# A recommender's interaction tower on one core: the loop's step put in another order

## The chip, the core and the metric

The kernel runs on one core of a Trainium2 chip. The core has TensorE (PE), VectorE (DVE), ScalarE (ACT), GpSimd (POOL) and SyncE (SP), each with an instruction stream of its own; they meet through semaphores. DMAs are issued by SP (plain ones) and by GpSimd (gathers). The metric is the device time of one execution in microseconds; lower is better.

## What is computed

For 2048 samples, 26 embedding rows of 128 numbers are looked up and put beside a dense row. The 351 products of all pairs of the 27 rows, and the dense row, go through a small network.

```
e = stack([tbl_f[ids[:, f]] for f in range(26)], axis=1)        # (2048, 26, 128)
combined = concatenate([dense[:, None, :], e], axis=1)          # (2048, 27, 128)
pairs = einsum('bnd,bmd->bnm', combined, combined)[:, TRIU_I, TRIU_J]
h = concatenate([dense, pairs, dense], axis=1)                  # 607 wide
h = maximum(h @ W_top1 + b_top1, 0)                             # 512
h = maximum(h @ W_top2 + b_top2, 0)                             # 256
y = h @ W_top3
```

## The kernel before

The batch is cut into 16 tiles of 128 samples; a step takes two tiles, its two sides, so there are 8 steps: the first and the last are written out, the six between are a hardware loop.

*Rows.* Eight small tables ("hot", 1000 or 1250 rows) lie in SBUF, split into a high and a low part. Their rows are fetched by one-hot matmuls: VectorE compares the step's ids, broadcast to all partitions (`ids_wide`), with row numbers (`onehots`, L665, L676; 66 instructions a step, three buffers), and TensorE multiplies table by one-hot (`hot_table`, L337, L349; 132 matmuls a step). One-hots of step i+1 are made during step i. The other 18 tables are "cold": GpSimd gathers 128 rows of each by an indirect DMA (`gather`, L312, L317; 18 for a side) into `rows[side]`, which has one buffer a side, in five groups of up to four slots. The indices come by a small load from SP for every tile (`load_ids`, L251). Slot 0 holds the dense rows (`load_dense`).

*Features.* `transpose_group` (L357, L365) turns a group's slots into one of three PSUM banks `bankT`; ScalarE or VectorE copies it to `featT` (`copy_group`, L547, L553; which engine, for side 0, says `on_scalar`, L96; side 1 is all ScalarE's). `copy_hot` (L568, L575) does so for the hot rows.

*Products.* `products` (L368, L380) makes the 27x27 gram of each sample by small matmuls, 256 instructions a side, into the one PSUM tile `gram`, in four parts. `triangle` (L690) has VectorE transpose 32x32 blocks and copy the triangle to `pairs`; `transpose_pairs` (L385) turns it into `bankZ`; `pairs_high` (L579) and `pairs_low` (L704) split it.

*Network.* `layer1` (L399), `layer2` (L453), `layer3` (L464) work on both sides at once, each product in three matmuls of high and low parts (L395 to L397); `hidden1`, `split_hidden1`, `hidden2` and `result` follow them on ScalarE and VectorE.

*Order.* Everything is ordered by hand, by the order of each engine's stream. In step i, TensorE (L488) transposes side 0, does `layer1` of step i-1 in between the parts of side 0's gram, transposes four groups of side 1, does `layer2` of step i-1 around `transpose_pairs(i, 0)` and the last group, then the two halves of side 1's gram with hot tables 0 and 1 between, `layer3` of step i-1, the other hot tables, and `transpose_pairs(i, 1)` amid them. So the network runs one step behind. VectorE (L726) makes one-hots 0 to 2 and splits hid1 ahead of `triangle(i, 0)`, one-hot 3 after `pairs_low(i, 0)`, the rest after `triangle(i, 1)`. SP (L286) loads in each trip: `ids_wide(i+1)`, once all one-hots made in step i-1 are done; then for each side the indices, once that side's rows of step i are gathered, and the dense rows, once group 0 is transposed. GpSimd (L325) gathers a side of step i+1 once its indices are there and the last group of that side of step i is transposed. The last step runs the network of steps 6 and 7, the latter partly under side 1's triangle (`layer1_early`, L425).

Of the kernel before, what the change touches and what calls it, by code (L numbers as in the profile page):

```python
# [4 lines left out]
P = 128  # L5
# [29 lines left out]
def dlrm_tower(nc, cold_ids, hot_ids, dense, cold, hot, w_dense, w_pairs, b1, w2, b2, w3, out):  # L35
# [11 lines left out]
    B, D = dense.shape  # L47
# [48 lines left out]
    def on_scalar(q):  # L96


        return q % 2 == 0

    ctx = ExitStack()
    with ctx:
# [9 lines left out]
        idx = [sb(f"idx{s}", [P, NC - 1], int32) for s in range(SIDES)]  # L112
# [4 lines left out]
        pairs = sb("pairs", [P, PLACES])  # L117
# [21 lines left out]
        stages = sb("stages", [P, max(sum(widths), B)])  # L139
        y_row = stages[0:1, 0:B]  # L140
        places = [stages[:, 0:widths[0]], stages[:, widths[0]:sum(widths)], hid1_whole[:, :, :].rearrange("p m b -> p (m b)"),
# [3 lines left out]
        gram = ctx.enter_context(nc.psum_tensor("gram", [P, S, S], fp32))  # L145
        bankZ = pb("bankZ")
        bankH = [pb(f"bankH{k}") for k in range(2)]

        idx_loaded = [sem(f"idx_loaded{s}") for s in range(SIDES)]
        gathers_begun = sem("gathers_begun")  # L150
# [32 lines left out]
        last1_full = sem("last1_full")  # L183
        last1_whole = sem("last1_whole")
        last1_high = sem("last1_high")
        last1_ready = sem("last1_ready")
        last2_full = sem("last2_full")
        last2_ready = sem("last2_ready")
# [3 lines left out]
        ids_t = cold_ids.rearrange("(t p) f -> t p f", p=P)  # L192
# [38 lines left out]
        def last_hidden1_bank(m):  # L231

            return (*bankH, *bankT[1:])[m]

        def last_hidden1_at(m):
            return last_hidden1_bank(m)[:, 0:SB]

        def hidden2_at(m):
            return bankH[0][:, m * SB:(m + 1) * SB]

        def last_hidden2_at(m):
            return (bankH[0], bankZ)[m][:, 0:SB]
# [7 lines left out]
        def _(sp):  # L250
            def load_ids(i, side):  # L251
                t = i * SIDES + side
                sp.dma_start(idx[side][:, :], ids_t[bass.ds(t, 1), :, :].rearrange("a p f -> p (a f)"))\
                  .then_inc(idx_loaded[side], 16)

# [16 lines left out]
            load_ids(0, 0)  # L272
# [5 lines left out]
            load_whole(1)  # L278
            load_dense(0, 0)
            load_ids(0, 1)  # L280
# [24 lines left out]
        def _(pool):  # L305
# [6 lines left out]
            def gather(i, side):  # L312
                for q, group in enumerate(GROUPS):
                    for slot in group:
                        if slot:
                            f = slot - 1
                            nc.gpsimd.indirect_dma_start(  # L317
                                rows[side][:, slot, :], None, cold[f][:, :],
                                bass.IndirectOffsetOnAxis(ap=idx[side][:, f:f + 1], axis=0),
                            ).then_inc(rows_loaded[side][q], 16)  # L320

            for side in range(SIDES):
                pool.wait_ge(idx_loaded[side], 16)
                gather(0, side)
            with pool.Fori(1, STEPS) as i:  # L325
                for side in range(SIDES):
                    pool.wait_ge(idx_loaded[side], i * 16 + 16)

                    k, count = filled(i - 1, side, len(GROUPS) - 1)
                    pool.wait_ge(bankT_full[k], count)  # L330

                    nc.gpsimd.sem_inc(gathers_begun, 1)
                    gather(i, side)

        @block.tensor
        def _(pe):
# [31 lines left out]
            def products(i, side, part):  # L368


                if part == 0:

                    upto = VISITS.index(("T", side, len(GROUPS) - 1))
                    for k in range(NT):
                        pe.wait_ge(bankT_free[k], i * per_step[k] + (before_loop[k] + BANK[:upto + 1].count(k)))
                x = featT[side]
                for g in range(part * S // 4, (part + 1) * S // 4):
                    for a in range(P // S):
                        at = (a * S + g) * N
                        last = nc.tensor.matmul(gram[a * S:(a + 1) * S, g, 0:N - 1], x[:, at:at + S],  # L380
                                                x[:, at + 1:at + N], start=True, stop=True)
                if part == 3:
                    last.then_inc(gram_full, 1)
# [15 lines left out]
            def layer1(i, m):  # L399
# [5 lines left out]
                if m == M1 // 2:  # L405
                    pe.wait_ge(y_taken, i + 1)
# [7 lines left out]

            EARLY = (0, 1)

            def last_bank_free(i, m):
                if m == 1:
                    pe.wait_ge(y_taken, i + 1)
# [16 lines left out]
            def layer1_late(i, m):  # L436

                w = slice(m * P, (m + 1) * P)
                if m == 0:
                    pe.wait_ge(pairsT_ready, i * SIDES + SIDES)  # L440
# [391 lines left out]
```

## Time and profile before

| | |
|---|---|
| median of 3 executions (lowest, highest) | 461.99 us (460.21, 462.63) |
| the profiled execution's own span | 721.1 us |
| PE matmul busy | 370.9 us (51%) |
| POOL busy | 276.9 us (38%) |
| DVE busy | 247.9 us (34%) |
| ACT busy | 145.0 us (20%) |
| mean granted TensorE clock | 0.723 of full |

The profile is of one execution that was recorded; its span is far longer than the times of the executions that were not. Times in a timeline count from the start of the span. Busy time of PE is from a matmul's start to its modelled end, and matmuls overlap. A wait is the idle time of an engine ahead of an instruction; behind the arrow stands what ended it, where "issue" means nothing that the profile shows. The granted clock is 1.0 at 2.4 GHz and 0.5 at 1.2 GHz.

### The profile page before, as it was taken

The numbers are of one execution on the slowest core, as the hardware profiler recorded it, in microseconds if no ns is written. First come the engines' busy times: TensorE is split into PE (matmuls) and PEld (weight loads), VectorE is DVE, ScalarE is ACT, GpSimd is POOL, SyncE is SP. The second block draws the span as 40 slices with busy tenths as digits, with TensorE's granted clock in tenths as the row PEclk, the third lists the DMA queues.
The fourth block names the chain that finished last, engine by engine and source line by source line (L and its number), as shares of the span: only waits on it lengthen the run. The fifth ranks groups of instructions, "written<-read, shape, count | busy, mean of one in ns | idle before, by whom it ended". The sixth has DMA issues, their size and how long they took to land.

```text
span 721.1 us, 14317 instructions
## 1 busy us (share of the span) xinstructions
PE 370.9 (51%) x6130; PEld 335.2 (46%) x6130; DVE 247.9 (34%) x788; ACT 145.0 (20%) x213; POOL 276.9 (38%) x295
## 2 busy tenths in 40 slices
PE   2054523294361994129730595308950198313997
PEld 1054412194351893029630495207950197303986
DVE  2364505073320537007440266104370072600742
ACT  1021502022030132002500043000430025100352
POOL 6470174501726007730277104770067400773000
PEclk9565755598565797559955698557975599655999
DMA  4545711103211021210212034220222104210000
GB/s 89 141 129 168 80 51 35 42 9 65 51 27 52 2 63 51 52 32 8 69 51 55 15 34 58 52 54 0 57 50 54 36 0 66 54 51 25 0 4 2
DMA packets 31484, 34.89 MB, mean 48 GB/s; under 512 B 7850, under 2 KB 26340, under 8 KB 31460
## 3 DMA queue, kind: packets, MB, share of 16 engines
q1 hardware_dynamic: 22244, 15.66, 11.6%
q0 software_dynamic: 9216, 18.89, 10.2%
q8 instruction: 18, 0.29, 0.2%
q14 instruction: 6, 0.04, 0.0%
HBM read 34.52 MB, written 0.01 MB: 48 GB/s over the span
## 4 chain that ended last, share of the span: by engine, by line
PE 37%; issue 35%; DMA 8%; another core or an unknown queue 8%; ACT 5%; SPq 3%; DVE 3%; ACTq 0%; DVEq 0%
PE bankT L349 16%; PE gram L380 10%; ACT featT L553 4%; DMA stages<-in_tbl 3%; SPq L270 3%; DMA square<-in_tbl 3%; PE bankH L395 3%; PE bankH L396 2%; PE bankH L397 2%; DMA ids_wide<-in_hot_ids 2%; PE bankT L365 2%; DVE onehot L676 2%; PE bankH L467 1%; SPq L276 1%
## 5 line engine op out<-in xcount | busy, mean ns | idle before, releaser
L317 POOL DMA_INDIRECT rows<-in_tbl,idx x288 | 276.1, 959 | 378.9 <-DMA idx<-in_cold_ids 234.1
L676 DVE TENSOR_SCALAR onehot<-ids_wide,row_no 125x256 fp32r<-125x256 int32 x528 | 150.6, 361 | 331.5 <-PE bankT L349 268.8
L380 PE MATMUL gram<-featT 128*32 128x26 f32 x4096 | 77.2, 204 | 234.8 <-issue 217.3
L380 PEld LDWEIGHTS gram<-featT 128*32 128x32 f32 x4096 | 61.2, 120 | 252.4 <-issue 246.1
L349 PE MATMUL bankT<-onehot,table_high 125*128 125x256 f32 x528 | 147.4, 313 | 50.7 <-DVE table_low L662 42.7
L349 PE MATMUL bankT<-onehot,table_low 125*128 125x256 f32 x528 | 142.5, 304 | 0.0
L349 PEld LDWEIGHTS bankT<-onehot,table_high 125*128 125x128 f32 x528 | 113.2, 214 | 55.6 <-DVE table_low L662 30.0
L349 PEld LDWEIGHTS bankT<-onehot,table_low 125*128 125x128 f32 x528 | 113.5, 215 | 0.0
L553 ACT COPY featT<-bankT 128x512 f32<-128x512 f32 (+1 forms) x64 | 67.2, 1164 | 71.8 <-remote 49.9
L365 PE MATMUL bankT<-ident,rows 128*128 128x128 f32 x304 | 48.5, 302 | 28.2 <-ACT featT L553 23.3
L575 ACT COPY featT<-bankT 128x256 f32<-128x256 f32 x64 | 38.4, 718 | 88.9 <-PE bankT L349 88.9
L365 PEld LDWEIGHTS bankT<-ident,rows 128*128 128x128 f32 x304 | 37.9, 155 | 34.5 <-issue 30.9
L395 PE MATMUL bankH<-hid_high,w_high 128*128 128x256 f32 x60 | 23.2, 386 | 34.1 <-DVE hid_low L716 34.1
L395 PEld LDWEIGHTS bankH<-hid_high,w_high 128*128 128x128 f32 x60 | 15.9, 265 | 35.2 <-DVE hid_low L716 35.2
L595 ACT ACTIVATE hid<-bankH,b2s 128x256 f32<-128x256 f32 x14 | 5.9, 471 | 129.1 <-remote 105.7
L553 DVE COPY featT<-bankT 128x512 f32<-128x512 f32 x16 | 19.1, 1194 | 35.6 <-PE bankT L365 35.6
L693 DVE STREAM_TRANSPOSE square<-gram 128x832 f32<-128x832 f32 x16 | 16.7, 1043 | 41.9 <-remote 23.5
L396 PE MATMUL bankH<-pairsT_low,wp_high 128*128 128x256 f32 (+1 forms) x96 | 27.7, 289 | 0.0
L395 PE MATMUL bankH<-pairsT_high,wp_high 128*128 128x256 f32 (+1 forms) x96 | 27.7, 289 | 0.0
L397 PE MATMUL bankH<-pairsT_high,wp_low 128*128 128x256 f32 (+1 forms) x96 | 27.7, 288 | 0.0
L601 ACT COPY stages<-bankH 1x256 f32 (+1 forms) x7 | 2.5, 362 | 117.4 <-PE bankH L467 117.4
L588 ACT ACTIVATE hid_whole<-bankH,b1s 128x256 f32<-128x256 f32 x28 | 11.8, 472 | 52.4 <-PE bankH L397 33.7
(76 smaller groups left out, 312.0 us busy)
## 6 DMA issues: line engine op xcount, KB each, us to landing
ids_wide<-in_hot_ids SPq DMA_DIRECT2D x7, 1024.0 KB
rows<-in_tbl,idx POOLq DMA_INDIRECT x288
stages<-in_tbl SPq DMA_DIRECT2D x3, 500.0 KB
rows<-in_dense SPq DMA_DIRECT2D x16, 64.0 KB, 11.6
hid_whole<-in_tbl SPq DMA_DIRECT2D x2, 500.0 KB
square<-in_tbl SPq DMA_DIRECT2D x2, 500.0 KB
ids_wide<-in_hot_ids SPq DMA_DIRECT2D x1, 896.0 KB
stages<-in_tbl SPq DMA_DIRECT2D x1, 625.0 KB
```

Source lines behind the costliest of these rows:

```text
L270: sp.dma_start(view, source).then_inc(staged[place], 16)
L317: nc.gpsimd.indirect_dma_start(rows[side][:, slot, :], None, cold[f][:, :], bass.IndirectOffsetOnAxis(ap=idx[side][:, f:f + 1], axis=0),). ...
L349: last = nc.tensor.matmul(o, table[h][x][0:R, c, :], onehot[h % OH][0:R, c, :], start=c == x == 0, stop=c == CH[h] - 1 and x == 1)
L365: last = nc.tensor.transpose(bankT[k][:, n * P:(n + 1) * P], rows[side][:, slot, :], ident[:, :])
L380: last = nc.tensor.matmul(gram[a * S:(a + 1) * S, g, 0:N - 1], x[:, at:at + S], x[:, at + 1:at + N], start=True, stop=True)
L395: nc.tensor.matmul(o, weight[0], value[0], start=start, stop=False)
L396: nc.tensor.matmul(o, weight[0], value[1], start=False, stop=False)
L397: return nc.tensor.matmul(o, weight[1], value[0], start=False, stop=stop)
L553: copy(dst, src).then_inc(bankT_free[k], 1)
L575: last = nc.scalar.copy(by_sample(side)[:, :, first:first + len(lot)].rearrange("p b n -> p n b"), src[:, :, side, :])
L676: last = nc.vector.tensor_scalar(onehot[h % OH][0:R, c, :], ids_wide[0:R, h, :], row_no[0:R, c:c + 1], None, ALU.is_equal)
L693: nc.vector.transpose(square[:, :, :], gram[:, :, 0:N - 1].rearrange("p g j -> p j g"))\
```

## The change

- The indices of all tiles lie in one buffer, loaded by two DMAs in the prologue; SP loads none in the loop.
- GpSimd's stream is written out for all 8 steps. It waits for each group to be transposed and then gathers that group for the next step.
- SP waits for the first group of each side and loads the dense rows, then loads `ids_wide`.
- TensorE's step is: ten groups of transposes; the grams of sides 0 and 1, undivided; both `transpose_pairs`; `layer1` to `layer3` of this step, with hot tables 0 and 1 before `layer2`, 2 and 3 after it, 4 to 7 after `layer3`. The gram of side 1 lies in the two banks of `bankH` (so `products` of side 1 waits for `y_taken`), and `triangle` of side 1 waits for `bankZ_full` of side 0, as `pairs` has one buffer.
- `on_scalar` now alternates for both sides, so VectorE copies five of the ten groups and ScalarE five.
- VectorE's step is: copies, `triangle` 0, dense parts, `triangle` 1, `pairs_low` of both, one-hots 0 to 2, `split_hidden1`, one-hots 3 to 7.
- The dense weights are split in the prologue, and TensorE waits for all splits and the small loads there. The loop takes steps 0 to 6; the special code for the network's last step is gone.
- `pairs` lies in the tile `stages`.

The first `step` below is TensorE's, the second VectorE's.

```diff
-    def on_scalar(q):
-        return q % 2 == 0
+    def on_scalar(side, q):
+        return (q + side) % 2 == 0
...
+        gram = [t[:, :].rearrange("p (g j) -> p g j", j=S) for t in (gram_first, bankH_both)]
...
-            load_ids(0, 0)
+            sp.dma_start(idx[:, 0, :], cold_ids[:, 0, :]).then_inc(first_idx_loaded, 16)
...
             load_whole(1)
+            sp.dma_start(idx[:, 1:TILES, :], cold_ids[:, 1:TILES, :]).then_inc(idx_loaded, 16)
             load_dense(0, 0)
-            load_ids(0, 1)
...
             with sp.Fori(0, STEPS - 1) as i:
-                sp.wait_ge(onehot_ready, (i + 1) * HOT)
-                load_ids_wide(i + 1)
-                for side in range(SIDES):
-                    for q, group in enumerate(GROUPS):
-                        gathered = len([slot for slot in group if slot])
-                        sp.wait_ge(rows_loaded[side][q], i * (16 * gathered) + 16 * gathered)
-                    load_ids(i + 1, side)
+                for side in range(SIDES):
                     k, count = filled(i, side, 0)
                     sp.wait_ge(bankT_full[k], count)
                     load_dense(i + 1, side)
+                sp.wait_ge(onehot_ready, (i + 1) * HOT)
+                load_ids_wide(i + 1)
...
+            for i in range(STEPS):
+                for side in range(SIDES):
...
+                    for q in range(len(GROUPS)):
+                        if i > 0:
+                            k, count = filled(i - 1, side, q)
+                            pool.wait_ge(bankT_full[k], count)
+                        gather_group(i, side, q)
...
+            def products(i, side):
...
+                if side:
+                    pe.wait_ge(y_taken, i + 1)
...
+            def step(i, last=False):
+                for side in range(SIDES):
+                    for q in range(len(GROUPS)):
+                        transpose_group(i, side, q)
+                for side in range(SIDES):
+                    products(i, side)
+                for side in range(SIDES):
+                    transpose_pairs(i, side)
+                for m in range(M1):
+                    layer1(i, m)
+                if not last:
+                    hot_rows(i, 0)
+                for m in range(M2):
+                    layer2(i, m)
+                if not last:
+                    hot_rows(i, 1)
+                layer3(i)
+                if not last:
+                    for m in range(2, len(LOTS)):
+                        hot_rows(i, m)
...
             def triangle(i, side):
                 dve.wait_ge(gram_full, i * SIDES + (side + 1))
+                if side:
+                    dve.wait_ge(bankZ_full, i * SIDES + side)
...
+            def step(i, last=False):
+                for side in range(SIDES):
+                    for q in range(len(GROUPS)):
+                        if not on_scalar(side, q):
+                            copy_group(i, dve, nc.vector.tensor_copy, side, q)
                 triangle(i, 0)
                 for side in range(SIDES):
                     dense_parts_of(i, side)
+                triangle(i, 1)
+                for side in range(SIDES):
+                    pairs_low(i, side)
+                if not last:
+                    for h in range(OH):
+                        onehots(i, h)
+                split_hidden1(i)
+                if not last:
+                    for h in range(OH, HOT):
+                        onehots(i, h)
```

## Rows read from the trace of the kernel before

**Rows 1.** The first line of the page.
```profile
span 721.1 us, 14317 instructions
```

**Rows 2.** Waits: engine, line <- what ended it: us in total, times, longest.
```profile
POOL rows L317 <- DMA idx<-in_cold_ids: 234.1, 8, 39.9
PE gram L380 <- issue: 217.3, 146, 8.3
```

**Rows 3.** Timeline of PE, steps 3 and 4: start, us, what, [idle before <-releaser].
```profile
406.15 1.50 PE L380 MATMUL gram<-featT 128*32 128x26 f32 x92 [0.45 <-issue]
...
410.56 1.29 PE L380 MATMUL gram<-featT 128*32 128x26 f32 x128
...
427.26 1.04 PE L365 MATMUL bankT<-ident,rows 128*128 128x128 f32 x8
...
429.70 0.98 PE L365 MATMUL bankT<-ident,rows 128*128 128x128 f32 x7 [0.29 <-ACT featT L553]
...
448.45 0.58 PE L395 MATMUL bankH<-hid_high,w_high 128*128 128x256 f32 x1 [6.86 <-DVE hid_low L716]
448.83 0.41 PE L396 MATMUL bankH<-hid_low,w_high 128*128 128x256 f32 x1
...
452.05 0.85 PE L365 MATMUL bankT<-ident,rows 128*128 128x128 f32 x3
...
454.08 0.28 PE L396 MATMUL bankH<-hid_low,w_high 128*128 128x256 f32 x1
...
457.94 0.53 PE L380 MATMUL gram<-featT 128*32 128x26 f32 x20 [3.11 <-ACT featT L553]
...
463.13 0.20 PE L380 MATMUL gram<-featT 128*32 128x26 f32 x1 [1.20 <-issue]
```

**Rows 4.** Timeline of POOL, first and last of a step's 36 gathers.
```profile
440.41 1.03 POOL L317 DMA_INDIRECT rows<-in_tbl,idx  x1 [39.93 <-DMA idx<-in_cold_ids]
...
484.52 0.95 POOL L317 DMA_INDIRECT rows<-in_tbl,idx  x1 [0.30 <-issue]
```

**Rows 5.** Timeline of ACT, the copy of group 4, side 1.
```profile
456.79 0.91 ACT L553 COPY featT<-bankT 128x384 f32<-128x384 f32 x1 [4.01 <-remote]
```

**Rows 6.** Timeline of SP's DMA issues at the end of a step.
```profile
424.10 0.38 SPq L262 DMA_DIRECT2D ids_wide<-in_hot_ids  x1
...
428.03 0.33 SPq L258 DMA_DIRECT2D rows<-in_dense  x1
428.70 2.38 SPq L253 DMA_DIRECT2D idx<-in_cold_ids  x1
```

**Rows 7.** Timeline of DVE, the same step.
```profile
417.53 6.40 DVE L676 TENSOR_SCALAR onehot<-ids_wide,row_no 125x256 fp32r<-125x256 int32 x24 [0.74 <-PE bankT L349]
...
439.48 7.85 DVE L676 TENSOR_SCALAR onehot<-ids_wide,row_no 125x256 fp32r<-125x256 int32 x26 [7.87 <-DMA ids_wide<-in_hot_ids]
...
449.38 1.04 DVE L693 STREAM_TRANSPOSE square<-gram 128x832 f32<-128x832 f32 x1
450.45 0.84 DVE L699 COPY pairs<-square 128x104 f32<-128x104 f32 x8
...
452.80 0.56 DVE L707 TENSOR_TENSOR pairsT_low<-bankZ,pairsT_high 128x384 fp32r<-128x384 f32 x1 [0.24 <-issue]
```

**Rows 8.** Timelines of SP, PE, DVE, POOL: prologue's end, step 0.
```profile
69.47 0.39 SPq L262 DMA_DIRECT2D ids_wide<-in_hot_ids  x1
...
77.99 1.27 PE L365 MATMUL bankT<-ident,rows 128*128 128x128 f32 x8
...
85.88 2.34 DVE L676 TENSOR_SCALAR onehot<-ids_wide,row_no 125x256 fp32r<-125x256 int32 x8 [1.53 <-DMA ids_wide<-in_hot_ids]
...
86.91 0.94 POOL L317 DMA_INDIRECT rows<-in_tbl,idx  x1 [31.36 <-DMA idx<-in_cold_ids]
```

**Rows 9.** Timelines of DVE and PE, the last one-hots and the last step.
```profile
675.82 4.02 DVE L676 TENSOR_SCALAR onehot<-ids_wide,row_no 125x256 fp32r<-125x256 int32 x15
...
704.76 1.05 PE L380 MATMUL gram<-featT 128*32 128x26 f32 x102 [2.10 <-issue]
```

More of the change, by code:

```diff
@@ L110, in sem @@
             return ctx.enter_context(nc.semaphore(name))
-        idx = [sb(f"idx{s}", [P, NC - 1], int32) for s in range(SIDES)]
+        idx = sb("idx", [P, TILES, NC - 1], int32)
         rows = [sb(f"rows{s}", [P, NC, D]) for s in range(SIDES)]
@@ L250, in _ @@
         def _(sp):
[L251 to L254, printed above, removed]
             def load_dense(i, side):
@@ L539, in _ @@
                 hot_rows(-1, m)
-            step(0, first=True)
             pe.wait_ge(split_ready, WHOLES)
             pe.wait_ge(small_loaded, 3 * 16)
-            with pe.Fori(1, STEPS - 1) as i:
+            with pe.Fori(0, STEPS - 1) as i:
                 step(i)
@@ L633, in _ @@
                     copied = (h - AHEAD) // PER_VISIT + 1
-            for n in range(HOT, WHOLES - 1):
+            for n in range(HOT, WHOLES):
                 high(n)
@@ L638, in _ @@
             act.wait_ge(small_loaded, 3 * 16)
-            step(0, first=True)
-            with act.Fori(1, STEPS - 1) as i:
+            with act.Fori(0, STEPS - 1) as i:
                 step(i)
             step(STEPS - 1, last=True)
-            for m in range(M1):
-                act.wait_ge(last1_full, m + 1)
-                nc.scalar.activation(hid1_whole[:, m, :], last_hidden1_at(m), ACT.Relu, bias=b1s[:, m:m + 1])\
-                  .then_inc(last1_whole, 1)
-            for m in range(M2):
-                act.wait_ge(last2_full, m + 1)
-                nc.scalar.activation(hid2[:, m, :], last_hidden2_at(m), ACT.Relu, bias=b2s[:, m:m + 1])\
-                  .then_inc(last2_ready, 1)
-            act.wait_ge(bankH_full[1], STEPS * 2 - 1)
-            nc.scalar.copy(y_row[:, (STEPS - 1) * SB:B], bankH[1][0:1, 0:SB]).then_inc(y_taken, 1)
         @block.vector
@@ L724, in dense_weights_low, with step @@
                 low(WHOLES - 1)
-            def step(i, first=False, last=False):
-                def make(*which):
-                    if not last:
-                        for h in which:
-                            onehots(i, h)
-                for q in range(len(GROUPS)):
-                    if not on_scalar(q):
-                        copy_group(i, dve, nc.vector.tensor_copy, 0, q)
-                if first:
-                    dense_weights_low()
-                    make(0)
-                else:
-                    make(*range(OH))
-                    split_hidden1(i - 1)
+            def step(i, last=False):
+                for side in range(SIDES):
+                    for q in range(len(GROUPS)):
+                        if not on_scalar(side, q):
+                            copy_group(i, dve, nc.vector.tensor_copy, side, q)
                 triangle(i, 0)
@@ L744, in step @@
                     dense_parts_of(i, side)
-                pairs_low(i, 0)
-                if first:
-                    make(*range(1, OH))
-                make(OH)
                 triangle(i, 1)
-                make(*range(OH + 1, HOT))
-                pairs_low(i, 1)
+                for side in range(SIDES):
+                    pairs_low(i, side)
+                if not last:
+                    for h in range(OH):
+                        onehots(i, h)
+                split_hidden1(i)
+                if not last:
+                    for h in range(OH, HOT):
+                        onehots(i, h)
             for side in range(SIDES):
@@ L763, in _ @@
                 low(n)
[L764 to L765 removed]
+            dense_weights_low()
+            with dve.Fori(0, STEPS - 1) as i:
                 step(i)
             step(STEPS - 1, last=True)
[L768 to L773 removed]
 N_TABLES = 26
@@ L813 @@
     arrays = {
-        "cold_ids": ids[:, cold], "hot_ids": ids[:, hot].T, "dense": dense,
+        "cold_ids": ids[:, cold].reshape(-1, P, len(cold)).transpose(1, 0, 2), "hot_ids": ids[:, hot].T, "dense": dense,
         **{f"tbl_{f}": tables[f] for f in range(N_TABLES)},
```

202 lines of the change are left out of this document (37 added, 165 removed).

## The prediction

> **What bounds the kernel now.** I read the page's head first [rows 1]: the profiled execution spans 721.1 us, the unprofiled ones have a median of 461.99 us. So 259 us of the span are not there in a plain execution, and the first question is which. The table of waits [rows 2] answers it: before the gram matmuls TensorE idles 217.3 us for "issue", a wait for nothing that the profile shows. The timeline of one step [rows 3] shows when: 128 gram matmuls take 1.29 us at 410.56, while no gather is issued (GpSimd waits until 440.41), but from 457.94 they come one by one, 1.2 to 2.6 us apart, for as long as GpSimd issues gathers [rows 4], and ScalarE gets what TensorE finished in that stretch late (the copy of group 4, transposed at 452.05, starts at 456.79) [rows 5]. Since 217 us of it would make up most of the 259, I take this stall for something that the recording adds, and rebuild a step without it.
>
> Which chain sets the step then? From one load of `ids_wide` to the next (the first at 424.10) [rows 6]. Step by step, with nothing but recorded durations: issue to landing, 424.10 to 439.48, 15.4; the one-hots of tables 0 to 2, 26 instructions, 7.85 [rows 7]; the splits of hid1, up to the triangle at 449.38, 2.1 [rows 7]; from there the end of layer 2's first block, `transpose_pairs` and group 4, to 452.9 in [rows 3], 3.5; layer 2's second block, 1.9; half a gram, 1.29; hot table 0, 16 matmuls at 0.12, 1.9; one-hot 3, 8 at 0.302, 2.4; triangle, 1.04 + 0.84, 1.9; one-hots 4 to 7, 32 at 0.302, 9.7; handoffs 0.5. Sum 48.4 us. The 0.302 is 7.85/26, while gathers run; without them the same instruction takes 6.40/24 = 0.267 [rows 7].
>
> The rival bound is GpSimd: 36 gathers a step, the first at 440.41 and the last at 484.52, so one in 1.26 us at most [rows 4]; the first starts a little late behind VectorE's work, I take 1.25, 45.0 us. It waits for `idx`, which is queued behind `ids_wide` (POOL's 39.93 us, 234.1 in all) [rows 2, 4]. In the rebuilt step it has 3.4 us to spare.
>
> **The sum for before.** The last one-hots of the prologue end at 69.5, where SP issues `ids_wide` [rows 8]. Step 0: that load lands at 85.88, then 66 one-hots at 0.302, 19.9, two triangles 3.8, dense parts and waits 2.4: 112.0, so 42.5. Six steps of 48.4 are 290.4. From the last one-hot, 675.82 + 4.02 = 679.8, to 721.1 are 41.3, less the stall of 2.10 before the gram at 704.76 [rows 9]: 39.2. Together 69.5 + 42.5 + 290.4 + 39.2 = 441.6. The median is 20.4 above it. I carry these 20.4 unchanged to the kernel after; they hold what lies around the span, and whatever my sum leaves out.
>
> The Trainium skill ("Runtime: NRT & Kernel Launch", section on the preamble/postamble breakdown) puts some 15 us around every launch. No run here shows it; by it 5 us of the 20.4 would be stalls in the steps. Nothing of the sum rests on that.
>
> **The change, part by part.**
> *idx loaded once.* Sixteen loads of 9 KB go, two come, 0.14 MB in the prologue. GpSimd no longer waits for SP. Removes the 16 us of the landing from its chain. Cost: it goes ahead of the table loads in the queue. `ids_wide` takes 15.4 us for 1 MB [rows 6, 7], so 0.14 MB are 2 us on the tables; 0 if the queue has room. I take 1.
> *Refill by group.* GpSimd waits for each of five groups instead of for the last: the 18 gathers of a side start after its first group, some 3 us sooner (the first is transposed by 428, the last at 430.7) [rows 3]. Behind each wait all later gathers are queued. The work stays 36 gathers of 1.25. It gains only if GpSimd bounds.
> *dense weights in the prologue.* DVE's sum and split and ScalarE's cast come ahead of the first transposes, and TensorE waits for all splits and the small loads there. Before, all of this lay between the transposes' start at 77.99 and the one-hots at 85.88 [rows 8], beside 3.4 us of copies: bounds 0 and 4.5 us. I take 1.5, two instructions of 512 columns and a handoff, like the low part of 384 columns in 0.56 [rows 7].
> *ids_wide moved.* SP asks for it behind both dense loads, so behind the first transposed group of side 1, and no longer at the end of the one-hots. Its landing is again in the step's chain.
> *One-hots moved.* All 66 now follow `pairs_low` of side 1, so none is made under the grams.
> *Pipelining removed.* The network uses this step's pairs; TensorE waits between gram 1 and layer 1 for triangle 1, transposes, cast and low part, with nothing to do. The second gram has its own PSUM (bankH), freed by `y_taken` long before: cost nothing. DVE's triangle 1 waits for `bankZ_full` of side 0, which comes while DVE makes the dense parts: nothing.
>
> **The step after.** From the first transpose of side 0. Five groups took 3.4 us (427.26 to 430.7) [rows 3], ten take 6.9, as the copies, 1.1 to 1.2 each, are shared by two engines. Side 1's first group is done at 4.0. SP issues the dense load and, 0.7 later, `ids_wide` (the gap of 428.03 to 428.70) [rows 6]: 4.9. Landing 15.4, and 1.0 for the dense rows ahead of it: 21.3. Meanwhile: two grams, 4 x 1.29, to 12.1; triangle 1 after triangle 0 and the dense parts to 14.8; transposes 0.5, cast 0.5, low 0.56 [rows 7], handoffs: `pairs_low` ends at 16.8. So the one-hots wait for the load, 4.5 us later. From 21.3 DVE sets the rest: 26 x 0.302 = 7.9, splits 2.2, 40 x 0.302 = 12.1, then hot table 7 on TensorE, 1.9, handoffs 0.4: 45.8. TensorE alone needs transposes 6.9 + 1, grams 5.2, gap 4.7, layer 1 48 x 0.12 = 5.8, hot tables 132 x 0.12 = 15.8, layer 2 2.9, layer 3 1.0: 43.3; GpSimd 45.0. Three chains within 2.5 us: 45.8 a step against 48.4, 2.6 less. Bounds: 45.0 by GpSimd; 50 if the load under gathers lands later, which before pays too.
>
> **The end.** After the last step's `pairs_low` at 16.8: layer 1 5.8, plus 2.6 for the lower clock after the gap; ReLU 0.84, splits 1.1, 18 matmuls 2.2, ReLU 0.84, layer 3 1.0, copy and store 2.2, handoffs 1.0: 34.4 from the first transpose. Cover is gone here: before, the first half of layer 1 lay beside the triangle.
>
> Sum: 78.0 [rows 8] + 2.5 (1 for idx, 1.5 for the dense weights) + 7 x 45.8 + 34.4 = 435.5, plus 20.4: **456 us**, 1.3% less.
>
> **The clock.** In this trace the granted clock is 1.2 GHz after a wait: after 6.86 us of waiting at 448.45 a matmul of 256 columns lasts 0.41 us (448.83), one at 454.08 0.28, the 2.4 GHz level [rows 3]; they start 0.21 and 0.12 apart, and 5.5 us pass between. The change adds a gap of 4.7 us to every step. In the forecast it costs nothing inside the steps, as layer 1 ends (22.6, or 25.2) under the wait for the load and DVE's one-hots.
> The Trainium skill ("TensorE: Matmul & The Clock Gate", section on HAM oscillation) warns that a wait in every trip of a loop makes TensorE start each one at the half clock, and so speaks against this change. By it the second rival is right.
>
> **The rivals.**
> 1. *GpSimd bounds both kernels.* For: 45.0 is 3.4 below the old chain, and in a plain execution gathers run beside VectorE's work all the time. If a gather costs 1.34, both have steps of 48.3 and the pipelining lost costs only the tail. GpSimd's gathers for step 1 begin at about 80 instead of 86.91 [rows 8], -7; the stretch from the last landing to the end grows from about 20 to 27.5, +7. Time 461. In this case the refill by group does not do what its name says. Against: nothing shows a gather above 1.25 in the steps.
> 2. *TensorE bounds after the change: slower.* Its place is the chain of 43.3, its point 45.8, so 2.5 us more decide. Half clock after the gap for 5.5 us: 2.7. Grams at the lower clock (92 in 1.50 at 406.15, 16 ns against 10) [rows 3]: 3.1. Together 49.1, 3.3 above the forecast, 23 us in seven steps: 479. If part of the stall of [rows 3] is real, both grams now stand under gathers and pay twice. Against: the grams follow ten groups of transposes, and in the last step such a stretch stayed at the high clock.
> 3. *More is gained.* If most of the 20.4 are stalls between group 4, the gram and the hot tables, up to 2.9 a step, only before has these in its chain; after hides 2.5 of them. Time 440.
>
> **Chances.** Forecast 0.50, rival 1 0.18, rival 2 0.25, rival 3 0.07. A measurement of this kernel can tell about 0.5% (2.3 us) from no change. Of the forecast's own range, 445 to 462, 0.03 falls in that band: faster 0.54, same 0.21, slower 0.25. The range over all goes from rival 3 to rival 2, 440 to 479, and leaves out what lies beyond either.
>
> **What would show it.** In the profile after: the one-hots' wait ends at `ids_wide`, 20 us or more after the step's first transpose (right), or at `pairs_low` (the load is hidden, rival 1 or 2). POOL's wait for `idx` is gone and its first gather of a step follows the first group. The profiled step again has the stall, now in both grams, over the 45 us of gathers: about 82 a step, a span near 700. The clock in layer 1 decides rival 2: 0.21 a matmul there and in the hot tables. Wrong would be a prologue over 5 us longer, or one-hots much slower than 0.302.

## The result and the profile after

Slower, not faster. The changed kernel takes 472.17 us (median of four, 470.77 to 472.24) against 461.1 for the kernel before beside it (459.14 to 462.63): ratio 1.0226, with a 95% interval of 1.0183 to 1.0270. The forecast was 456, from 440 to 479.

The page of the kernel after: its first line, the rows of the engines, the granted clock in 40 slices, and the queue that carries instructions (packets, MB, share).

```profile
span 470.4 us, 14167 instructions
...
PE 345.7 (73%) x6112; PEld 311.7 (66%) x6112; DVE 286.3 (61%) x808; ACT 123.3 (26%) x189; POOL 275.4 (59%) x295
...
PEclk9999677855999799979998899889988999899659
...
q8 instruction: 12, 0.20, 0.2%
```

The profiled execution took 472.24 us, so 1.8 us lie around its span of 470.4. That alone contradicts the 20.4 us that I carried from sum to median, and the 721.1 us of [rows 1] are nowhere to be seen.

Its waits, the lines that answer to [rows 2] and the two that the change made:

```profile
POOL rows L290 <- PE bankT L337: 55.2, 7, 21.2
...
DVE onehot L544 <- DMA ids_wide<-in_hot_ids: 22.2, 8, 9.6
...
PE gram L351 <- issue: 15.7, 2, 13.3
...
POOL rows L290 <- DMA idx<-in_cold_ids: 9.1, 2, 7.7
...
PE bankH L351 <- issue: 7.3, 5, 2.1
```

The wait for `idx` has gone out of the loop, as the change says. TensorE's wait for nothing ahead of the grams is 15.7 us instead of 217.3, but nearly all of it is one piece of 13.3. The timeline of TensorE in step 0 has it, and step 4 shows a step without it:

```profile
83.74 2.54 PE L351 MATMUL gram<-featT 128*32 128x26 f32 x169
99.59 1.65 PE L351 MATMUL gram<-featT 128*32 128x26 f32 x87 [13.31 <-issue]
...
103.44 2.22 PE L351 MATMUL bankH<-featT 128*32 128x26 f32 x128 [1.39 <-issue]
107.44 1.48 PE L351 MATMUL bankH<-featT 128*32 128x26 f32 x89 [1.78 <-issue]
...
284.28 1.04 PE L337 MATMUL bankT<-ident,rows 128*128 128x128 f32 x8
...
291.05 3.92 PE L351 MATMUL gram<-featT 128*32 128x26 f32 x256
295.10 3.84 PE L351 MATMUL bankH<-featT 128*32 128x26 f32 x256
...
304.26 0.58 PE L365 MATMUL bankH<-denseT_high,wd_high 128*128 128x256 f32 x1 [1.16 <-DVE pairsT_low L577]
304.64 0.41 PE L366 MATMUL bankH<-denseT_low,wd_high 128*128 128x256 f32 x1
```

The same step in windows (the stretch, its length in us, busy time and instructions of PE, PEld, DVE, ACT and POOL, granted clock, DMA share, GB/s): transposes, grams, gap, the first part of layer 1, its rest with layer 2's first matmuls.

```profile
284.28:291.05 6.77, 5.47 (x41) 3.97 (x39) 4.64 (x4) 5.87 (x7) 4.68 (x5) 1.00 0.20 58
291.05:299.00 7.95, 7.11 (x514) 5.91 (x514) 4.05 (x14) 0.63 (x1) 5.82 (x8) 1.00 0.90 83
299.00:304.26 5.26, 1.30 (x7) 0.69 (x7) 3.07 (x11) 0.96 (x2) 4.04 (x5) 0.80 1.02 79
304.26:309.00 4.74, 4.74 (x22) 4.74 (x23) 3.23 (x11) 0.00 (x0) 3.52 (x5) 0.50 0.57 189
309.00:315.00 6.00, 6.00 (x53) 6.00 (x52) 5.97 (x19) 1.68 (x4) 4.66 (x5) 1.00 0.21 55
```

TensorE is busy or between two of its own instructions nearly all of the step; only the gap of 5.3 us is a wait, and behind it layer 1 runs at 1.2 GHz for 4.7 us. VectorE still waits for `ids_wide`, but only 1.7 us:

```profile
256.03 0.56 DVE L577 TENSOR_TENSOR pairsT_low<-bankZ,pairsT_high 128x384 fp32r<-128x384 f32 x1 [1.57 <-ACT pairsT_high L467]
258.27 8.04 DVE L544 TENSOR_SCALAR onehot<-ids_wide,row_no 125x256 fp32r<-125x256 int32 x26 [1.69 <-DMA ids_wide<-in_hot_ids]
```

**Where the time went.** I cut both traces at the first transpose of each step. For before I use the recorded execution of the first experiment below, as the one of [rows 1] can't be compared.

| stretch | before, us | after, us | difference |
|---|---|---|---|
| to the first transpose | 76.72 | 76.58 | -0.1 |
| step 0 | 40.55 | 64.97 | +24.4 |
| steps 1 to 6 | 299.68 (49.95 each) | 285.91 (47.65 each) | -13.8 |
| last step | 38.55 | 42.94 | +4.4 |
| span | 455.5 | 470.4 | +14.9 |

So the steady step did become faster by about what I forecast (2.3 against 2.6 us), and the first and the last step took more than that back. The two first steps don't hold the same work: before, step 0 has no network in it (the network runs one step behind), so part of its 24.4 us is work that the other stretches of before hold. The experiments ask why the rest is there.

### The profile page after: what moved, and what is told of

Same layout as the page of the kernel before. It is cut to its first block, busy times and chain, and to the rows that moved or that the text cites. A ratio compares the mean times of both kernels' runs of the same rounds, so it can differ in the third digit from the quotient of the medians.

```text
span 470.4 us, 14167 instructions
## 1 busy us (share of the span) xinstructions
PE 345.7 (73%) x6112; PEld 311.7 (66%) x6112; DVE 286.3 (61%) x808; ACT 123.3 (26%) x189; POOL 275.4 (59%) x295
## 4 chain that ended last, share of the span: by engine, by line
PE 62%; DMA 12%; DVE 9%; issue 8%; ACT 7%; SPq 2%; ACTq 0%; DVEq 0%
PE bankT L321 24%; DMA stages<-in_tbl 9%; PE bankH L365 7%; PE bankH L351 6%; PE bankH L366 6%; PE gram L351 6%; PE bankH L367 6%; ACT featT L439 4%; PE bankT L337 4%; DMA square<-in_tbl 3%; PE bankZ L360 3%; DVE featT L439 2%; DVE square L563 2%; DVE pairsT_low L577 2%; PE bankH L397 2%
## 5 line engine op out<-in xcount | busy, mean ns | idle before, releaser
L439 DVE COPY featT<-bankT 128x512 f32<-128x512 f32 (+1 forms) x40 | 44.6, 1133 | 40.1 <-PE bankT L337 39.5
L439 ACT COPY featT<-bankT 128x512 f32<-128x512 f32 (+1 forms) x40 | 44.5, 1157 | 7.3 <-PE bankT L337 7.0
L351 PE MATMUL gram<-featT 128*32 128x26 f32 x2048 | 28.2, 197 | 18.1 <-issue 15.7
L351 PEld LDWEIGHTS gram<-featT 128*32 128x32 f32 x2048 | 23.6, 111 | 23.1 <-issue 23.0
L351 PE MATMUL bankH<-featT 128*32 128x26 f32 x2048 | 29.6, 204 | 10.1 <-issue 7.3
L351 PEld LDWEIGHTS bankH<-featT 128*32 128x32 f32 x2048 | 25.2, 120 | 14.4 <-issue 13.6
L365 PE MATMUL bankH<-pairsT_high,wp_high 128*128 128x256 f32 x96 | 32.3, 337 | 0.0
L366 PE MATMUL bankH<-pairsT_low,wp_high 128*128 128x256 f32 x96 | 32.0, 334 | 0.0
L367 PE MATMUL bankH<-pairsT_high,wp_low 128*128 128x256 f32 x96 | 31.9, 332 | 0.0
L360 PE MATMUL bankZ<-ident,stages 128*128 128x128 f32 x48 | 12.1, 378 | 22.4 <-DVE pairsT_low L577 22.4
## 6 DMA issues: line engine op xcount, KB each, us to landing
ids_wide<-in_hot_ids SPq DMA_DIRECT2D x7, 1024.0 KB, 16.4
```

What stands on the lines that cost most here:

```text
L351: last = nc.tensor.matmul(gram[side][a * S:(a + 1) * S, g, 0:N - 1], x[:, at:at + S], x[:, at + 1:at + N], start=True, stop=True)
L360: last = nc.tensor.transpose(bankZ[:, c * P:(c + 1) * P], pairs[:, c * P:(c + 1) * P], ident[:, :])
L365: nc.tensor.matmul(o, weight[0], value[0], start=start, stop=False)
L366: nc.tensor.matmul(o, weight[0], value[1], start=False, stop=False)
L367: return nc.tensor.matmul(o, weight[1], value[0], start=False, stop=stop)
L439: copy(dst, src).then_inc(bankT_free[k], 1)
```

## The experiments

**1. The kernel before, once more.** No edit. Theory A says that the 217 us of TensorE's wait belong to that one recording.

> The kernel before, once more, for a trace whose span belongs to the measured time. The trace of the kernel after spans 470.4 us in an execution of 472.24 us, so only 1.8 us lie around a span, and the 20.4 us that the prediction carried as a remainder are not there. Theory A (what the 721.1 us trace added is the stall before the gram matmuls, and the step of before is longer than the 48.4 us that I rebuilt): a span near 459 us, steps of about 50 us from one ids_wide load to the next, gram stalls only where code runs for the first time. Theory B (the stall under gathers is real): the span is again near 720 us.

457.36 us, span 455.5. Its page and waits:

```profile
span 455.5 us, 14317 instructions
```
```profile
DVE onehot L676 <- DMA ids_wide<-in_hot_ids: 71.4, 9, 10.2
POOL rows L317 <- DMA idx<-in_cold_ids: 65.2, 9, 31.0
...
PE bankH L395 <- DVE hid_low L716: 32.3, 5, 6.7
PE gram L380 <- issue: 15.7, 3, 8.7
```

The wait ahead of the gram is 15.7 instead of 217.3 us. Theory A holds: the stall of [rows 3] isn't in a plain execution. Three pieces remain, and all three lie where TensorE runs a piece of code for the first time: step 0 (4.74), the first trip of the loop (8.74), and the last step (2.23), which is written out.

**2. The gather side of the change alone,** in the old order: indices loaded once, GpSimd written out, refill group by group.

```diff
-    sp.dma_start(idx[side][:, :], ids_t[bass.ds(t, 1), :, :].rearrange("a p f -> p (a f)"))
+    sp.dma_start(idx[:, 1:TILES, :], cold_ids[:, 1:TILES, :]).then_inc(idx_loaded, 16)
...
-                    k, count = filled(i - 1, side, len(GROUPS) - 1)
-                    pool.wait_ge(bankT_full[k], count)
-                    gather(i, side)
+                    for q in range(len(GROUPS)):
+                        if i > 0:
+                            k, count = filled(i - 1, side, q)
+                            pool.wait_ge(bankT_full[k], count)
+                        gather_group(i, side, q)
```

> The order of before on TensorE, VectorE and ScalarE, with the gather side of the change alone: indices loaded once, GpSimd written out and refilling group by group. SP keeps ids_wide first. If the kernel before is bound by the chain from ids_wide over the one-hots and TensorE, as predicted: 461 within 2 us. If GpSimd's late start behind idx bounds it: 5 to 20 us faster. If the written-out GpSimd stream costs fetches: slower.

455.4 us, ratio 0.997, interval 0.9928 to 1.0013: no difference that can be told. VectorE's wait for `ids_wide` stays at 72.1 us. So GpSimd doesn't bound before; that the load of the ids does is what the sixth run tests.

**3. The changed kernel written out,** its loops on TensorE, ScalarE and VectorE replaced by seven copies. Theory C: what stalls the grams is the fetching of instructions that an engine hasn't run yet.

```diff
-            with pe.Fori(0, STEPS - 1) as i:
+            for i in range(STEPS - 1):
```

> The kernel after with steps 0 to 6 written out on TensorE, ScalarE and VectorE instead of looped. Theory C (the 13.3 + 1.4 + 1.8 us for issue before the grams of step 0 are TensorE waiting for its instructions, as the code runs for the first time): every step stalls like step 0 or the last one, 6 to 17 us in each of steps 1 to 6, time 510 to 570 us. Theory D (it is something else of step 0, such as contention with the prologue's DMAs): steps 1 to 6 stay at 47.7 us, time 472 us.

576.44 us, a little more than the 510 to 570 expected, span 574.4: 64.9 us for each of steps 1 to 6 instead of 47.65. From its page the instruction queue, four times the packets of the looped kernel:

```profile
q8 instruction: 48, 0.79, 0.6%
```

and its waits and TensorE's timeline in step 2:

```profile
PE gram L351 <- issue: 97.2, 8, 14.7
PE bankH L351 <- issue: 26.9, 16, 2.3
```
```profile
229.35 1.74 PE L351 MATMUL gram<-featT 128*32 128x26 f32 x96 [12.31 <-issue]
...
233.30 1.95 PE L351 MATMUL bankH<-featT 128*32 128x26 f32 x128 [1.74 <-issue]
...
236.75 1.74 PE L351 MATMUL bankH<-featT 128*32 128x26 f32 x97 [1.50 <-issue]
```

Now every step has the stall of step 0. A packet carries 0.79 MB / 48 = 16.5 KB, and the waits come 128 small matmuls (with their 128 weight loads) apart. The counts fit TensorE: six more copies of the step bring 36 more packets, six a copy, and a step holds 767 matmuls and 766 weight loads, six times 256 instructions but for three. Theory C holds. What it leaves open is why the first wait of a written-out step is 12.3 to 14.7 us and the next two 1.2 to 2.0.

**4. The load of the ids first in SP's trip,** as the kernel before has it.

```diff
             with sp.Fori(0, STEPS - 1) as i:
+                sp.wait_ge(onehot_ready, (i + 1) * HOT)
+                load_ids_wide(i + 1)
                 for side in range(SIDES):
                     k, count = filled(i, side, 0)
                     sp.wait_ge(bankT_full[k], count)
                     load_dense(i + 1, side)
-                sp.wait_ge(onehot_ready, (i + 1) * HOT)
-                load_ids_wide(i + 1)
```

> The kernel after with SP loading ids_wide at the start of its trip, as before, instead of behind both dense loads. Theory E (TensorE bounds the step of 47.7 us; VectorE's wait for ids_wide of 1.6 us is covered, since TensorE does not wait for a one-hot): 472 us, no change. The prediction's own theory (the landing of ids_wide starts the chain of the step): 1.6 us a step, about 460 us.

467.89 us, ratio 1.0251, interval 1.0153 to 1.0350, against 1.0226 for the changed kernel: no gain that can be told. In the loop it trades one wait for another: the steps alternate between 47.5 and up to 54.5 us, as TensorE's transposes now wait for gathered rows, whose transfers run beside the load.

```profile
PE bankT L336 <- DMA rows<-in_tbl,idx: 13.5, 3, 6.7
```

But in step 0 it did what I hadn't looked for. SP's timeline, then TensorE's:

```profile
66.29 0.39 SPq L241 DMA_DIRECT2D ids_wide<-in_hot_ids  x1
```
```profile
83.07 2.50 PE L350 MATMUL gram<-featT 128*32 128x26 f32 x169
86.91 1.17 PE L350 MATMUL gram<-featT 128*32 128x26 f32 x87 [1.34 <-issue]
```

The stall of 13.31 us behind the 169th matmul is 1.34, and step 0 takes 52.8 us instead of 64.97.

**5. The gathers held back.** Theory F: the fetch waits behind the gathers for step 1, which the change starts earlier. GpSimd holds them until both grams of step 0 are done.

```diff
+                        if i == 1 and side == 0 and q == 0:
+                            pool.wait_ge(gram_full, 2)
```

> The kernel after, with GpSimd's first refill (for step 1) held until both grams of step 0 are done. Theory C (TensorE waits for its own instructions in the first pass through the loop's code; 12 fetches of 16 KB against 48 without a loop): the stall before the grams of step 0 stays at 13 to 17 us. Theory F (it is the gathers that hold TensorE's fetches up): the stall falls to under 5 us. Step 1 comes late in both cases, as its gathers start about 30 us later.

484.48 us, and the stall stays, although GpSimd issues nothing until 105.26:

```profile
105.26 0.94 POOL L290 DMA_INDIRECT rows<-in_tbl,idx  x1 [49.05 <-PE bankH L353]
```
```profile
96.52 1.39 PE L353 MATMUL gram<-featT 128*32 128x26 f32 x87 [11.98 <-issue]
```

Theory F falls.

The same run shows something else. Its first 169 gram matmuls, with no gather issued, take 1.62 us, 9.6 ns each; in the kernel after, under gathers, the same 169 take 2.54 us, 15.0 ns each, at the same granted clock of 1.00.

```profile
82.92 1.62 PE L353 MATMUL gram<-featT 128*32 128x26 f32 x169
```

The last step of the kernel after, where the gathers are over, has the lower price too: 158 in 1.54 us at 434.42.

**6. The old order with its own bound taken out.** The second kernel, with `ids_wide` loaded in two parts: tables 0 to 2 of the step after next as soon as their one-hots are made, tables 3 to 7 after the last one-hot.

```diff
-                load_ids_wide(i + 1)
+                load_ids_wide(i + 1, 1)
...
+                if more:
+                    sp.wait_ge(onehot_ready, (i + 1) * HOT + OH)
+                    load_ids_wide(i + 2, 0)
```

> The order of before with the gather side of the change, and ids_wide loaded in two parts: tables 0 to 2 right after their one-hots, a step ahead, tables 3 to 7 after the last one-hot. If the landing of ids_wide (16.6 us, VectorE's wait of some 10 us in each step) holds the step of before at 50.1 us: steps of 45 to 47 us, where GpSimd's 45.0 ends it, and 430 to 440 us, below both kernels. If something else holds it: 455 us.

415.99 us, ratio 0.9075, interval 0.9017 to 0.9133: far faster than both kernels, and below the 430 to 440 expected. Its waits:

```profile
POOL rows L314 <- PE bankT L361: 18.4, 2, 18.1
PE gram L376 <- issue: 13.1, 4, 6.0
DVE onehot L674 <- DMA ids_wide<-in_hot_ids: 12.9, 2, 8.2
```

The wait for the ids falls from 72.1 to 12.9 us, all of it in the prologue, and GpSimd, once it refills at 73.46, hardly waits again: 252 gathers of 1.25 us are 315 of the 414.5. So the landing of the ids was the bound of the kernel before, and the gathers are next.

**7. The clock's share.** The changed kernel with 28 extra matmuls in the gap ahead of layer 1, whose output is overwritten unread.

```diff
                 for side in range(SIDES):
                     transpose_pairs(i, side)
+                    for _ in range((20, 8)[side]):
+                        nc.tensor.matmul(bankT[0][:, 0:SB], wd[0][:, 0:P], wd[1][:, 0:SB], start=True, stop=True)
```

> The kernel after with 28 matmuls of 256 columns between the pair transposes and layer 1, where TensorE waits in every step; their output is overwritten and used by nobody. If the half clock in layer 1 (0.21 us a matmul for some 4.4 us) comes from this wait and TensorE bounds the step: 1.5 to 2 us less a step, 47.7 to about 46, and 457 to 462 us. If TensorE does not bound: 472 us. If the filler is on the path itself: up to 3 us more a step.

461.98 us, ratio 1.0049, interval 1.0007 to 1.0092. That is 10.2 us less than the 472.17 without, but the two were measured apart: by the ratios to the kernel before beside each (1.0226 and 1.0049) it is about 8. In the profiled executions the steps give 7.3 of the 8.8 us between the spans; the other 1.5 lie ahead of the first transpose, where the filler isn't. A whole step in windows, and its first matmuls of layer 1:

```profile
232.35:278.94 46.59, 42.99 (x794) 38.70 (x793) 34.28 (x99) 13.86 (x22) 34.07 (x36) 1.00 0.37 78
```
```profile
252.30 0.28 PE L366 MATMUL bankH<-denseT_low,wd_high 128*128 128x256 f32 x1
252.41 0.28 PE L367 MATMUL bankH<-denseT_high,wd_low 128*128 128x256 f32 x1
```

The clock stays at 1.00 (0.93 over the same step without the filler), a matmul of layer 1 lasts 0.28 instead of 0.41 us, and the steady step is 46.6 instead of 47.65. That is 1.1 us, not the 1.5 to 2 expected: TensorE now waits more for VectorE's split of hid1 (4.8 us in all against 1.4), so VectorE's chain is close behind.

**8. The kernel before written out.** Theory G: before has slack where its fetches wait. Theory H: it has none.

```diff
-            with pe.Fori(1, STEPS - 1) as i:
+            for i in range(1, STEPS - 1):
```

> The kernel before with steps 1 to 6 written out on TensorE, ScalarE and VectorE instead of looped, as was done with the kernel after (574.4 us of span, +104). In before, the step in which the loop's code ran for the first time had 8.7 us of stall before a gram, yet took 51.3 us against 49.7 on average for the next five. Theory G (the fetches cost before little, as TensorE waits for other things in each step and long matmuls stand between the quarter grams): 1 to 3 us more in each of steps 2 to 6, 463 to 475 us. Theory H (a fetch costs either order the same): 17 us more in each, about 545 us.

465.13 us against 458.52 beside it. TensorE's wait grows by 41 us over e0's 15.7:

```profile
PE gram L380 <- issue: 56.6, 10, 10.1
```

but a step grows by only 1.3 us, to 51.2. Theory G holds: a stall of 8 to 10 us ahead of side 1's gram (in step 6 one of 3.85 in its place) costs the old order little, whose step is set by VectorE waiting for its ids (72.6 us in all here, 71.4 in the first run). In the new order nearly all of it is on the path: the third run's step grew by 17.2 us for some 17 of stalls.

**9 and 10. The load of the ids against the fetch.** Theory L, formed on the fourth run: the fetch waits behind the 1 MB of `ids_wide`. Theory M: it is slow by itself. Both kernels are the written-out one of the third run, so that every step asks the question; SP's loop is written out too.

```diff
+                sp.wait_ge(gram_full, (i + 1) * SIDES)
                 sp.wait_ge(onehot_ready, (i + 1) * HOT)
                 load_ids_wide(i + 1)
```

> The changed kernel with TensorE's, ScalarE's, VectorE's and SyncE's steps written out, and ids_wide of the next step requested only when both grams of the step are done. Same work and output. Theory L (TensorE's instruction fetches, which the written-out form needs in every step, wait behind the 1 MB ids_wide load; without it a fetch costs little): the long idle ahead of the first gram, 12 to 14 us in each written-out step so far, falls to under 4 us, the gram's 'issue' wait from 97.2 us in all to under 50. Then the late load decides the step: grams end about 20 us after the first transpose, landing 15.4 later, 66 one-hots at 0.302 = 20, one handoff: 57 a step, span about 520. Theory M (the fetch is slow by itself, whatever else is moved): the 12 to 14 us stay ahead of the gram, the load is requested later still, and a step takes 65 + 8 = about 73, span near 630.

545.08 us, span 543.1, 60.8 us a step. The waits, and the timeline of a step's grams:

```profile
DVE onehot L545 <- DMA ids_wide<-in_hot_ids: 87.2, 9, 11.4
PE bankH L352 <- issue: 27.9, 16, 2.3
PE gram L352 <- issue: 10.8, 8, 1.8
```
```profile
269.74 1.54 PE L352 MATMUL gram<-featT 128*32 128x26 f32 x102 [1.13 <-issue]
```

The gram's stall falls from 97.2 to 10.8 us in all; in each written-out step from 13.6 to 1.3, with the same instructions fetched (48 packets in both). The later waits, in side 1's gram, stay as they were (26.9 and 27.9 in all). The late load costs the step in its place, as Theory L says, though 60.8 and not the 57 that I had worked out.

The tenth kernel requests the load first in the trip instead:

> The same written-out kernel with ids_wide requested first in SyncE's trip, as soon as the one-hots of the step before are done, ahead of the dense rows. Same work and output. Theory L: the fetch stall ends where the load lands, and the load now lands 5 to 15 us earlier in the step, so the first gram's idle shrinks from 12 to 14 us to 0 to 7 and part of it may move to the transposes: step 55 to 60, span 500 to 540. Theory M: the idle ahead of the gram stays 12 to 14 us and the step 65, span 574.

519.07 us, span 517.0, 57.6 us a step. SP's timeline, then TensorE's in step 3:

```profile
241.99 0.38 SPq L241 DMA_DIRECT2D ids_wide<-in_hot_ids  x1
```
```profile
261.39 1.63 PE L351 MATMUL gram<-featT 128*32 128x26 f32 x102 [6.78 <-issue]
```

The load is requested 3.3 us ahead of the step's first transpose (245.33), and the stall ends 19.4 us after the request. In the kernel after the same distance is 99.59 - 81.98 = 17.6, in the third run 16.7 to 19.0 over its seven steps (229.35 - 212.68 = 16.7 in step 2). The load takes about 16 us to land (median 15.9 in the third run, 16.4 in the kernel after), so wherever it is put, the stall ends within some 3 us of its landing. Theory M falls twice.

**11. Both losses taken out at once:** the filler of the seventh run, and `ids_wide` of step 1 alone requested ahead of step 0's transposes. For this SP's loop is written out.

```diff
+                if i == 0:
+                    sp.wait_ge(onehot_ready, HOT)
+                    load_ids_wide(1)
                 for side in range(SIDES):
...
-                sp.wait_ge(onehot_ready, (i + 1) * HOT)
-                load_ids_wide(i + 1)
+                if i > 0:
+                    sp.wait_ge(onehot_ready, (i + 1) * HOT)
+                    load_ids_wide(i + 1)
```

> The changed kernel with its two named losses taken out together: the 28 extra matmuls behind transpose_pairs that keep the granted clock up (their output is overwritten unread), and ids_wide of step 1 requested ahead of step 0's transposes, later steps' loads left where the change put them. If the account is complete and additive: the filler is worth 10.2 us (472.2 - 462.0), the earlier first load 12.2 (step 0 of 64.97 against 52.8 with the load first), so 472.2 - 10.2 - 12.2 = 449.8, ratio to before about 0.98 with before near 459: the new order would then be faster, as forecast. Rival: the load in step 0 only moves the wait to the one-hots of step 0 or to step 1's gathers, and the time stays at 458 to 462, ratio 1.00.

449.21 us (expected 449.8), ratio 0.982, interval 0.9771 to 0.9869. TensorE's timeline in step 0:

```profile
82.12 2.66 PE L353 MATMUL gram<-featT 128*32 128x26 f32 x169
86.00 1.18 PE L353 MATMUL gram<-featT 128*32 128x26 f32 x87 [1.21 <-issue]
```

Step 0 takes 51.75 us, steps 1 to 6 46.4 each. The two losses add up, and without them the new order is 1.8% faster than the old one as it stands. That the sum came out within 0.6 us is partly luck, as the 10.2 in it was nearer 8. Nor does it show the new order to be the better one: the old one had no filler, though its granted clock is lower in the steady step (0.87 to 0.93, against 0.93 in the kernel after), and the sixth run makes the old one faster still.

## Why the prediction was wrong

Put beside each other, my sum for after and its trace: 80.5 and 76.6 to the first transpose, 45.8 and 65.0 for step 0, 274.8 and 285.9 for the next six, 34.4 and 42.9 for the end, and 20.4 and 1.8 around it: 455.9 and 472.2.

**The step that failed: step 0 was counted as one of seven alike.** It holds 16.5 us of stalls (13.31, 1.39, 1.78) that I had no term for. I had the row in hand: [rows 2] calls it "issue", a wait for nothing that the profile shows, and I gave the whole row to the recording. Most of it was (the first run), but under it lay a real stall, wherever TensorE meets code for the first time and a large load is under way. The row's own longest piece, 8.3 us, stands in the first trip of the loop (178.11 in that trace), where the first run has 8.74. The change moves that load: before, it is requested at 69.11 in the recorded execution of the first run, 7.6 us ahead of the first transpose, and step 0's stall is 4.74, ending at 87.84, 18.7 after the request; after, SP asks for it behind both dense loads, at 81.98, 1.8 us ahead of the first gram. "*ids_wide moved* ... its landing is again in the step's chain" was the right edit with the wrong victim.

**The end** is 8.5 us longer than my 34.4. The last step is a second copy of the code, so it pays fetches again, 6.3 us (2.35, 1.88 and 2.08), and its grams take 6.8 us without these stalls, where I had 5.2. In the kernel before the end came out at 38.7, its stall of 2.23 left out as in my 39.2: that was the side that rows showed.

**The 20.4 us carried over** were not what lies around the span, which is 1.8. Cut at the requests for `ids_wide`, the recorded execution of the first run has 46.3 us for step 0 where my sum had 42.5, and 49.9 a step up to the last one-hot where it had 48.4 (the load took 15.9 on average from request to one-hots, not 15.4; what the rest is I haven't taken apart), then 40.9 to the end with the stall. So 14 us of the 20.4 lay inside the span, 2 around it, and the rest is the distance between 457.36 and the median of 461.99. That the total for after missed by only 16 us is luck: without the 20.4 my sum is 435.5 for a span of 470.4, 35 us short.

**The steady step.** The gain was right, 2.3 against 2.6 us, its reason only in part. I had VectorE behind the load of the ids as the bound, at 45.8. The load lands when forecast, 21.7 us after the first transpose (21.3 forecast), but `pairs_low` ends at 20.0 instead of 16.8, so only 1.7 us of wait are left, and TensorE bounds: its chain, which I had at 43.3, is 47.65. Grams 7.85 us instead of 5.2; layer 1 7.8 instead of 5.8; gap 5.4 instead of 4.7; transposes 6.8 instead of 7.9; hot tables, layer 2 and 3 as forecast. That is the second rival's mechanism (49.1), in milder form: it expected the half clock under layer 1 and gave it 2.7, and the seventh run takes out 1.1 a step; and it had the price of the grams, 16 ns an instruction, but for the wrong reason. They take 15 ns at a granted clock of 1.00, because gathers are issued beside them. My 10 ns came from the row at 410.56 in [rows 3], of which I had written myself that no gather was issued there; the 16 ns at 406.15 are those of the lower clock. The change puts both grams of a step under gathers.

The Trainium skill ("TensorE: Matmul & The Clock Gate", section on HAM oscillation) says that a long enough wait in every trip of a loop makes the work behind it start at the low clock each time. The trace agrees: every step's layer 1 starts at 1.2 GHz. By the seventh run that is worth 8 to 10 us of the kernel, and with it taken out the new order stands within 0.5% of the old one (ratio 1.0049).

**The prologue** held only in the sum (76.58 to the first transpose against 76.72, where I had put 2.5 more), and that is luck: two terms cancel. With the gather side of the change alone the first transpose comes at 72.28 (second run) and 72.13 (sixth), so I had that side's sign wrong. In the kernel after, the last one-hot matmul starts at 73.68, and TensorE then waits 2.6 us for the dense weights, which I had put at 1.5:

```profile
76.58 1.76 PE L337 MATMUL bankT<-ident,rows 128*128 128x128 f32 x8 [2.63 <-DVE wd_low L530]
```

**What held.** GpSimd's wait for `idx` gone, with nothing gained by it, as GpSimd did not bound (the second run): the first rival falls, which had it bound both. The landing of the ids as the bound of before (the sixth run: 9% from hiding it). The third rival falls: nothing of the remainder was hidden by the new order.

**What stays open.** Why a gram matmul takes 15 ns under gathers and 10 without at the same granted clock of 1.00: the fifth run shows that the gathers do it, not by what way. (Behind a stall the clock is at 0.50, and there the price is 15 to 16 ns without gathers too, 1.93 us for 128 in step 0 of the fifth run.) And by what way the fetch and the load meet: the runs show that one ends with the other, not which queue or engine they share.

## What to carry to other kernels

A wait for "issue" that appears once, where TensorE runs code for the first time, was a fetch of instructions here: cost it per copy of the code (prologue, first trip, written-out last step), and ask which large load is under way then. Moving a load changes what it delays as well as what waits for it. And when a sum misses the median by 4%, find the missing part before the difference of two such sums is trusted for 1%.

## What I had not expected of the hardware

- TensorE's instructions arrive in packets of 16.5 KB. A fetch costs a dense stretch of small matmuls 1.1 to 2.5 us when no load of `ids_wide` is under way. When it meets that load of 1 MB it ends 15 to 19 us after the load's request: 12.0 to 14.7 us of stall in the kernel after and its variants where the load starts just ahead of the grams (1.3 against 13.6 us a step between the ninth run and the third).
- At a granted clock of 1.00 a small gram matmul takes 15 ns while GpSimd issues gathers and 10 ns while it doesn't (2.54 against 1.62 us for the same 169, kernel after and fifth run).
- Written-out code is not free: 64.9 instead of 47.65 us a step in the order where TensorE bounds, 51.2 instead of 49.95 where it doesn't.
- 28 matmuls whose result nobody reads made a kernel 1.7% faster (ratio 1.0049 against 1.0226), by keeping the granted clock at 1.00 through a gap of 5.3 us.
- One recorded execution can hold a stall of 217 us that another of the same kernel, 455.5 us long, has not.
